# Rotated values from rounded parts, and another order of the hand-over from the attention to the last block

## What was changed

1. In a sharing cycle ScalarE rounds the head's output weight to float32r (`split_o`) and its half of the values (`copy_values`); VectorE makes the rest of the values; GpSimd makes the rest of the weight, VectorE that of the first two. `outer` becomes three float32r matmuls of 128x512. The other cycles keep the plain matmul.
2. Room for this: three buffers of the output weight in place of four, one of the bias in place of two; the rounded weight lies over the first input-weight buffer, so the last block's first load moves from cycle 32 to cycle 50.
3. At the hand-over, the last block's first up product moves from cycle 61 to after the last `outer`, its silu to after ScalarE's last cycle, the last turn ahead of the `weigh` before it, and the two arms of the flag's branch change places.

```diff
-WO_RING, WK_RING = 4, 3
+WO_RING, WK_RING = 3, 3
+POOL_O = 2
...
 # SyncE
-                if n == 2 * BLOCK:
-                    sp.wait_ge(few_lo_ok, 1)
+                if n == 3 * BLOCK + 2:
+                    sp.wait_ge(u_mm, 3 * BLOCK)
                     load_a(A30, A30 % 2, w3[0][:, 0:2 * D])
-                if WO_RING <= n + 2 < HN:
-                    load_o(n + 2)
+                if WO_RING <= n + 1 < HN:
+                    load_o(n + 1)
...
 # GpSimd
+            for n in range(POOL_O, HN):
+                if shared(n):
+                    pool.wait_ge(wo_hi_ok, shared_count(n))
+                    pool.tensor_tensor(wo_lo[n % 2][:], wo[n % WO_RING][:], wo_hi[n % 2][:].bitcast(F32),
+                                       ALU.subtract).then_inc(wo_rest_ok, 1)
             normalise(2)
...
 # TensorE, outer(n)
+                    if shared(n):
+                        pe.wait_ge(v_lo_ok, shared_count(n))
+                        if n < POOL_O:
+                            pe.wait_ge(wo_lo_ok, n + 1)
+                        else:
+                            pe.wait_ge(wo_rest_ok, shared_count(n) - POOL_O)
...
                         if shared(n):
-                            few_values = v_sb[par][:, half * P:(half + 1) * P]
+                            mm = passes(bank[1][:], v_hi[par][:], v_lo[par][:], wo_hi[par][:], wo_lo[par][:], True, True)
                         else:
                             pe.wait_ge(kept_v_ok, shared_count(n - BLOCK))
-                            few_values = kept_v[n % BLOCK]
-                        mm = pe.matmul(bank[1][:], few_values, wo[slot][:], start=True, stop=True)
+                            mm = pe.matmul(bank[1][:], kept_v[n % BLOCK], wo[slot][:], start=True, stop=True)
...
 # TensorE, the cycles
+                    if n >= 1:
+                        turn(n - 1)
                     if n == HN:
                         weigh(n - 2)
-                    if n >= 1:
-                        turn(n - 1)
...
-                    if few and n == UP_30:
-                        pe.wait_ge(added_ok, HN)
-                        up(A30 % 2, 0, HALVES * F1, last=True, into=bank[2])
...
-                if not few:
-                    pe.wait_ge(added_ok, HN)
-                    up(A30 % 2, 0, HALVES * F1, last=True, into=bank[2])
+                pe.wait_ge(added_ok, HN)
+                up(A30 % 2, 0, HALVES * F1, last=True, into=bank[2])
                 pe.wait_ge(u_ok, HN)
                 weigh(HN - 1)
...
-            with pe.If(has_low > 0):
+            with pe.If(has_low < 1):
+                last_block(False)
+            with pe.Else():
                 last_block(True)
-            with pe.Else():
-                last_block(False)
...
 # ScalarE
+            def split_o(n):
+
+                act.wait_ge(wo_dma[n % WO_RING], 16 * (n // WO_RING + 1))
+                if n >= 2:
+                    act.wait_ge(u_mm, n - 1)
+                act.activation(wo_hi[n % 2][:], wo[n % WO_RING][:], ACT.Copy).then_inc(wo_hi_ok, 1)
...
                 act.activation(v_sb[n % 2][:], bank[3][:], ACT.Copy).then_inc(v_ok, 1)
+                if shared(n):
+                    own = half_of(n)
+                    act.wait_ge(v_ok, n + 1)
+                    act.activation(v_hi[n % 2][:], v_sb[n % 2][:, own * P:(own + 1) * P], ACT.Copy).then_inc(v_hi_ok, 1)
...
+                if n >= 0 and not late:
+                    split_o(n)
...
-                if n == HN - 2:
-                    silu(A30, HALVES * F1, True, 0)
...
+            silu(A30, s0, True, 0)
             split_b(T30, T30 % 2)
             copy_turned(HN - 1)
...
 # VectorE
+                if n >= 1 and shared(n - 1):
+                    rest_values(n - 1)
                 if n >= 0:
                     divide(n)
...
+                if 0 <= n < POOL_O:
+                    rest_o(n)
```

More of the change, by code:

```diff
@@ L71 @@
 BLOCK = HEADS // 2
-WO_RING, WK_RING = 4, 3
+WO_RING, WK_RING = 3, 3
+POOL_O = 2
 FEATURES_1 = BLOCK - LEAD_T - 2
 FEATURES_2 = {HN - 10: 0, HN - 7: 1, HN - 6: 2, HN - 5: 3}
-LOAD_30, GATE_30, UP_30 = HN - 6, HN - 4, HN - 3
+LOAD_30, GATE_30 = HN - 6, HN - 4
 def half_of(n):
@@ L129, in sem @@
             return ctx.enter_context(nc.semaphore(name))
+        with ExitStack() as sharing:
+            wo_hi = [sharing.enter_context(nc.sbuf_tensor(f"wo_hi{i}", [P, D], F32R)) for i in range(2)]
         a_raw, a_hi, a_lo = two("a_raw", [P, 2 * C * P]), two("a_hi", [P, 2, C, P], F32R), two("a_lo", [P, 2, C, P], F32R)
@@ L180, in decoder_kernel @@
         prob_t = two("prob_t", [P, N])
-        bias_sb = two("bias_sb", [P, GH * P])
+        bias_sb, wo_lo = sb("bias_sb", [P, GH * P]), two("wo_lo", [P, D], F32R)
         piece_raw = [prob_t[0][:], prob_t[1][:], prob[0][:].rearrange("p b k -> p (b k)"), prob[1][:].rearrange("p b k -> p (b k)"),
@@ L185, in decoder_kernel @@
         piece = [raw.bitcast(I32) for raw in piece_raw]
+        with ExitStack() as sharing:
+            v_hi = [sharing.enter_context(nc.sbuf_tensor(f"v_hi{i}", [P, P], F32R)) for i in range(2)]
         mask_words = sb("mask_words", [P, BATCH, SEQ // 4], U32)
@@ L188, in decoder_kernel @@
         mask_add = [sb(f"mask_add{j}", [P, BATCH, P], BF16) for j in range(GH)]
+        with ExitStack() as sharing:
+            v_lo = [sharing.enter_context(nc.sbuf_tensor(f"v_lo{i}", [P, P], F32R)) for i in range(2)]
         few_add, key_scale = sb("few_add", [P, BATCH, FEW]), sb("key_scale", [P, 2])
@@ L227, in decoder_kernel @@
         kept_k_ok, kept_v_ok = sem("kept_k_ok"), sem("kept_v_ok")
-        bias_dma = [sem("bias_dma0"), sem("bias_dma1")]
+        bias_dma = sem("bias_dma")
         const_dma, mask_dma, resid_dma, out_dma = sem("const_dma"), sem("mask_dma"), sem("resid_dma"), sem("out_dma")
@@ L254, in decoder_kernel @@
         few_dma, few_hi_ok, few_lo_ok, ctx_dma = sem("few_dma"), sem("few_hi_ok"), sem("few_lo_ok"), sem("ctx_dma")
+        wo_hi_ok, wo_lo_ok, wo_rest_ok = sem("wo_hi_ok"), sem("wo_lo_ok"), sem("wo_rest_ok")
+        v_hi_ok, v_lo_ok = sem("v_hi_ok"), sem("v_lo_ok")
         many_ok, keys_flag_ok = sem("many_ok"), sem("keys_flag_ok")
@@ L294, in load_bias @@
             def load_bias(g):
-                if g >= 2:
-                    sp.wait_ge(score_mm, (g - 1) * GH)
-                sp.dma_start(bias_sb[g % 2][:], bias[head_of(g * GH) // GH]).then_inc(bias_dma[g % 2], 16)
+                if g >= 1:
+                    sp.wait_ge(score_mm, g * GH)
+                sp.dma_start(bias_sb[:], bias[head_of(g * GH) // GH]).then_inc(bias_dma, 16)
             def load_q(n):
@@ L380, in _ @@
                 load_v(n)
-                load_bias(n)
+            load_bias(0)
             load_o(0)
@@ L394, in _ @@
                     load_k(n + LEAD_K + WK_RING)
-                if WO_RING <= n + 2 < HN:
-                    load_o(n + 2)
+                if WO_RING <= n + 1 < HN:
+                    load_o(n + 1)
                 if 2 <= n + 2 < HN:
                     load_v(n + 2)
-                if n == 2 * BLOCK:
-                    sp.wait_ge(few_lo_ok, 1)
+                if n == 3 * BLOCK + 2:
+                    sp.wait_ge(u_mm, 3 * BLOCK)
                     load_a(A30, A30 % 2, w3[0][:, 0:2 * D])
-                if n % GH == 1 and 2 <= n // GH + 2 < HALVES * GROUPS:
-                    load_bias(n // GH + 2)
+                if n % GH == GH - 1 and 0 < n // GH + 1 < HALVES * GROUPS:
+                    load_bias(n // GH + 1)
                 if n == LOAD_30:
@@ L745, in add_bias @@
                     else:
-                        pe.wait_ge(bias_dma[g % 2], 16 * (g // 2 + 1))
-                        rows = bias_sb[g % 2][:].rearrange("p (h k) -> p h k", h=GH)
+                        pe.wait_ge(bias_dma, 16 * (g + 1))
+                        rows = bias_sb[:].rearrange("p (h k) -> p h k", h=GH)
                         rows = rows[:, j, :].unsqueeze(1).broadcast_to([P, HB, SEQ])
@@ L1359, in rest_v, with rest_values, rest_o @@
                 low(wv_lo[n % 2], wv[n % 2][:], wv_hi[n % 2].bitcast(F32)).then_inc(wv_lo_ok, 1)
+            def rest_values(n):
+                own = half_of(n)
+                dve.wait_ge(v_hi_ok, shared_count(n))
+                low(v_lo[n % 2][:], v_sb[n % 2][:, own * P:(own + 1) * P], v_hi[n % 2][:].bitcast(F32)).then_inc(v_lo_ok, 1)
+            def rest_o(n):
+                dve.wait_ge(wo_hi_ok, n + 1)
+                low(wo_lo[n % 2][:], wo[n % WO_RING][:], wo_hi[n % 2][:].bitcast(F32)).then_inc(wo_lo_ok, 1)
             def few_bias_rests():
```

## What the kernel has to compute

```python
x = _rmsnorm(hidden_states, ln_weight)
h_q = (x @ w_q.T).reshape(b, lq, H, DH)
h_k = (key_value_states @ w_k.T).reshape(b, lk, H, DH)
h_v = (key_value_states @ w_v.T).reshape(b, lk, H, DH)
score = jnp.einsum('bqhd,bkhd->bhqk', h_q, h_k) + position_bias[None]
score = jnp.where(m, score, -jnp.inf)
score = jnp.where(m, jax.nn.softmax(score, axis=-1), 0.0)
attn = jnp.einsum('bhqk,bkhd->bqhd', score, h_v).reshape(b, lq, H * DH)
out = attn @ w_out.T
...
gate = jnp.einsum('bsh,ih->bsi', x, Wg) * ag
up = jnp.einsum('bsh,ih->bsi', x, Wu) * au
out = jnp.einsum('bsi,hi->bsh', jax.nn.silu(gate) * up, Wd) * ad
```

## Baseline

| | |
|---|---|
| time, median of 3 | 747.49 us |
| the profiled execution: its own time, its span | 748.19 us, 746.4 us |
| TensorE (PE) busy | 714.0 us, 96% |
| VectorE (DVE) / ScalarE (ACT) / GpSimd (POOL) busy | 522.3 / 408.7 / 95.0 us |
| the chain that ended last | PE 84%, DVE 5%, DMA 4%, issue 3%, ACT 2% |
| mean granted TensorE clock | 0.986 |

### One profiled run, no edit

One profiled execution on the slowest core, in us unless ns is written; L12 is line 12 of the kernel. 1 busy time (PEld: TensorE's weight loads), 2 busy tenths in 40 slices (PEclk: granted clock), 3 DMA queues, 4 the chain that ended last, 5 costly groups with the idle time before them and its releaser, 6 DMA issues.

```text
span 746.4 us, 12270 instructions
## 1 busy us (share of the span) xinstructions
PE 714.0 (96%) x4082; PEld 557.0 (75%) x4082; DVE 522.3 (70%) x848; ACT 408.7 (55%) x747; POOL 95.0 (13%) x88
## 2 busy tenths in 40 slices
PE   8999999999999999999999999999989969998993
PEld 6788888888878888777667777877756538887882
DVE  6556587578764876676976677667898738569565
ACT  6342323333255766776776677667767644553552
POOL 2000000074002700000000000000050004005403
PEclk9999999999999999999999999999999979999997
DMA  8455542546566765676997776677895513442631
GB/s 305 151 207 203 171 141 70 159 149 213 169 213 197 243 204 186 202 243 226 332 317 247 239 244 200 189 236 232 277 299 183 196 44 127 130 163 87 202 123 56
DMA packets 70680, 145.09 MB, mean 194 GB/s; under 512 B 7920, under 2 KB 8192, under 8 KB 69984
## 3 DMA queue, kind: packets, MB, share of 16 engines
q1 hardware_dynamic: 69200, 137.26, 55.8%
q0 software_dynamic: 1200, 6.70, 2.3%
q10 hardware_dynamic: 224, 0.39, 0.2%
HBM read 142.23 MB, written 2.10 MB: 193 GB/s over the span
## 4 chain that ended last, share of the span: by engine, by line
PE 84%; DVE 5%; DMA 4%; issue 3%; ACT 2%; POOL 1%; SPq 1%; ACTq 0%; DVEq 0%; POOLq 0%
PE bank L555 38%; PE acc L555 16%; PE acc L861 8%; PE bank L764 7%; PE bank L839 7%; PE bank L729 6%; DMA wv<-wvh 1%; DMA b_raw<-b 1%; PE bank L588 1%; PE bank L742 1%; PE bank L791 1%; DMA a_raw<-a 1%; POOL resid L530 1%; DVE score L1569 1%; DVE neg_max L1575 1%
## 5 line engine op out<-in xcount | busy, mean ns | idle before, releaser
L1313 DVE TENSOR_TENSOR a_lo<-a_raw,a_hi 128x1024 fp32r<-128x1024 f32 (+3 forms) x47 | 56.9, 1211 | 90.8 <-ACT a_hi L1024 83.3
L555 PE MATMUL bank<-feat_hi,a_hi 128*128 128x512 f32 x260 | 102.2, 393 | 0.1
L555 PE MATMUL bank<-feat_lo,a_hi 128*128 128x512 f32 x260 | 101.5, 390 | 0.0
L555 PE MATMUL acc<-b_hi,tile_hi 128*128 128x512 f32 x224 | 88.3, 394 | 4.0 <-DVE tile_lo L1313 2.1
L555 PE MATMUL acc<-b_hi,tile_lo 128*128 128x512 f32 x224 | 87.9, 393 | 0.0
L861 PE MATMUL acc<-u_sb,prob_t 32*128 32x512 f32 x512 | 74.1, 647 | 5.1 <-ACT u_sb L1217 3.9
L764 PEld LDWEIGHTS bank<-t_ring,xn 128*128 128x128 f32 x512 | 62.0, 192 | 8.5 <-issue 7.2
L1041 ACT ACTIVATE tile_hi<-pair 128x512 fp32r<-128x512 f32 x54 | 33.9, 628 | 62.8 <-DVE pair L1375 33.9
L457 POOL TENSOR_SCALAR scale<-moments 128x4 f32<-128x4 f32 (+1 forms) x9 | 2.6, 288 | 509.7 <-DVEq L1445 509.4
L555 PE MATMUL bank<-feat_hi,a_lo 128*128 128x512 f32 x172 | 67.0, 389 | 0.0
L1184 ACT ACTIVATE t_ring<-bank 128x512 f32<-128x512 f32 x64 | 38.2, 597 | 50.9 <-PE bank L729 50.6
(11 more groups left out here) (160 smaller groups left out, 1659.6 us busy)
## 6 DMA issues: line engine op xcount, KB each, us to landing
wqi<-ax SPq DMA_DIRECT2D x64, 256.0 KB, 3.2
wq<-wqn SPq DMA_DIRECT2D x64, 256.0 KB, 3.7
wv<-wvh SPq DMA_DIRECT2D x64, 256.0 KB, 4.0
wo<-bx SPq DMA_DIRECT2D x64, 256.0 KB, 3.9
a_raw<-w SPq DMA_DIRECT2D x22, 512.0 KB, 3.7
wk<-ax SPq DMA_DIRECT2D x43, 256.0 KB, 3.7
a_raw<-a SPq DMA_DIRECT2D x21, 512.0 KB, 5.1
b_raw<-b SPq DMA_DIRECT2D x34, 256.0 KB, 2.7
```

The lines of the kernel that those rows point to most:

```text
L555: mm = pe.matmul(out_ap, w, x, start=start and k == 0, stop=stop and k == len(products) - 1, skip_group_check=True)
L1313: return dve.tensor_tensor(out_ap, whole, high, ALU.subtract)
```

## On the chip

Change in run time: -0.38%.

The changed kernel takes 744.65 us, the median of 20 runs (742.96 to 747.54), against 747.5 us for the kernel before: a ratio of 0.9962 (95% interval 0.9952 to 0.9972), 2.9 us faster. The forecast was 737.5 us.

A forecast was written before the change was run, and what follows sets the result against it. TensorE was taken to bound the sharing cycles. The rotation's 5 to 6 us, less 1 us for ScalarE's later copies, plus the hand-over's 5 to 6 us gave about 10 us: 737.5 us, 8 times in 10 between 732.5 and 743.5.

The forecast's parts named there:

- the products are shorter: Rotation in 32 sharing cycles: three float32r products take 0.67 us, not 0.85 us, saving 0.18 us each, 5 to 6 us.
- the step that put all the added work on engines with room for it: Sharing cycles: roundings fit ScalarE's 1.20 us idle time, GpSimd has room for a subtraction; 1 us off for ScalarE's later copies.
- the hand-over: Silu and up product moved behind the last rotation, the arm falling through: 5 to 6 us saved in all.
- the waits: At the hand-over, the up product fills TensorE's time while ScalarE does silu and the last two copies: 3 us saved.
- the clock: At the last block's first matmuls, the clock then stays up: 1.5 us saved.
- the branch's gap: At the branch after the hand-over, 1 us of the 2.27 us gap saved, as the arm now falls through.
- The rival that was named: ScalarE stops for the output weight, every rotation waits 0.5 us: about 753 us; slower by over 0.2% had 0.06.

## Review

### Why the prediction was wrong

**The main cause.** The change is two changes with opposite signs. The new order of the hand-over, alone on the kernel before, takes 741.02 us, 6.7 us less than the 747.68 us beside it. The rotation in three products adds 3.6 us to that, though the products themselves are shorter: with the same products but no roundings and rests after cycle 1 the kernel takes 738.8 us. The work that makes the parts, on ScalarE, VectorE and GpSimd, costs 5.9 us, more than the shorter products save.

**Right: the products are shorter.** The forecast had 0.85 us for the plain float32 rotation, 0.67 us for three float32r products, and 5 to 6 us in 32 cycles. The trace shows 0.70 us, and about 4.8 us.

**Wrong: the step that put all the added work on engines with room for it, at a cost of 1 us.** The forecast read ScalarE's idle time of 1.20 us ahead of the key copy and fitted the weight's rounding (0.63 us) into it. Three things were missed.

- That idle time belongs to cycles with key products, about 6.0 us long. In the short sharing cycles without them, about 4.75 us long, ScalarE had 0.80 us ahead of its copy of the kept values (0.28 us are left of it). The two roundings together take 0.63 + 0.31 = 0.94 us there, and TensorE stands 0.15 us longer ahead of the next products.
- The place in the list counts, not the idle time of the whole cycle. The 128x128 rounding, 0.31 us long, came between two copies, and TensorE waits for the second: weigh comes 0.14 us later in 11 of 32 cycles. This is about as much as the shorter rotation gained, so that there the gain is nearly zero. With this rounding moved behind the exponentials those waits went in all but two cycles and the ones behind weigh stayed. The kernel took 743.86 us, only 0.8 us less than the changed kernel, since half of what went in its trace came back in two waits for weight loads.
- GpSimd's and VectorE's parts were taken as free. Without GpSimd's subtractions the kernel took 743.25 us, 1.4 us less. In its trace 1.25 us go in one cycle, where TensorE had waited for GpSimd's first rest, and 1.6 us at the ends of the two blocks, where VectorE, held up by GpSimd, had come late; waits for weight loads took much of it back.

Taken away one after the other, in this order, GpSimd's rests are worth 1.4 us, the weight's rounding 1.8 us, and the values' rounding and rest 2.6 us, each to within about 1 us.

**Right, and a little too small: the hand-over.** The forecast counted 3 us for the waits, 1.5 us for the clock and 1 us of the branch's gap, 5 to 6 us; it brought 6.7 us. The term that was too small is the branch: its gap of 2.27 us went altogether, not by 1 us. The other two were near: the traces have 5.1 us ahead of the last block's first matmul, so 2.8 us of waits without the gap, and 1.6 us behind it, where the low clock was. With only the two arms put back the kernel took 747.49 us, so that their order with the clock behind it is worth 2.8 us by the medians, where the forecast had 2.5 us for both.

**The rival that was named did not come.** It had ScalarE stop for a late output weight, with a time of about 753 us. In the trace ScalarE waited for that load once, 0.5 us. (With the rounding of the values moved it waited 1.10 us, and TensorE lost 0.8 us by it in that cycle; so the mechanism exists, but in one cycle and not in 32.) The way in which the rotation lost time was not late data, but copies that TensorE waits for, standing behind new work in ScalarE's list.

**A gain can be taken back further on.** In a cycle after the first 16 TensorE waits for a weight load: 1.15 us in the kernel before, 0.73 us with the hand-over alone, 1.50 us in the kernel without the parts, which also waits 0.57 us in a later cycle. These waits take 1.3 us from the three products without their parts, which are only 2.2 us better than the plain rotation and not 4.8 us. The other reasons that the traces show are the parts still made in cycles 0 and 1 and 0.7 us by which that execution was late before the attention began.

**What stays open.** Why GpSimd began its first subtraction at 272.05 us, when the rounded weight it needed had been written by 262.74 us, no row tells: the wait, 7.97 us, has no releaser that the profile shows, nor has one of 5.84 us on GpSimd just ahead of it, before its all-reduce. What sets the length of the waits for weight loads is open too; they differ by up to 0.8 us from kernel to kernel, as much as some of the steps that are compared here. It was not tried whether the parts can be made cheaply enough, for instance ahead of the attention.

### What to carry to other kernels

Work that is moved off the bottleneck engine is free only where no copy that this engine waits for stands behind it in the other engine's list: read the idle time of each kind of cycle, at the place in the list where the new step goes, not of one cycle as a whole. When a change bundles two independent edits, run each alone; here the better kernel was the one with half of the change (741.02 against 744.65 us). Put the arm of a branch that usually runs right behind the branch. The kernel after has a second place for this: in the branch ahead of the attention (`many_keys`) the usual arm still comes second, and TensorE's first matmul behind it reads

```profile
221.74 0.36 PE L573 MATMUL bank<-a_hi,wk_hi 128*128 128x256 f32 x1 [1.35 <-issue]
```

Changing places there was not tried, so that 1.35 us is no measured gain.

### What the runs showed of the hardware

- The order of the arms of a branch on TensorE: a gap of 1.91 to 2.27 us ahead of the first matmul of the second arm and none ahead of the first, and low-clock matmuls behind the gap (0.63 us, against 0.39 to 0.40 us). With the arms put back in the changed kernel the granted clock was 1.00 ahead of the gap (604 to 608 us) and 0.50, the 1.2 GHz level, behind it (610.3 to 612 us). In the kernel before it had fallen earlier: 0.52 from 602 to 604 us, after TensorE's wait of 1.78 us for ScalarE.
- A VectorE tensor_tensor with both inputs in SBUF does not share its time with a GpSimd tensor_tensor: begun 0.06 us after one (507.71 against 507.65 us), it took 1.77 us in place of 0.69 us, and ended 0.54 us after GpSimd's 1.29 us were over. A VectorE reduction that ran wholly inside one of GpSimd's subtractions (439.71 us, inside 439.64 to 440.94 us) took its usual 0.68 us. The Trainium skill says so in "SBUF — State Buffer", under "Who interferes with whom": a DVE instruction with two SBUF inputs contends with a GpSimd instruction that reads SBUF, and the second to start is blocked; the trace agrees. In 19 such cases VectorE took 0.86 to 1.78 us in place of 0.69 us or less; without GpSimd's work the kernel took 1.4 us less.
